# Two-layer transformer with routed experts: the last granule turns of layer 0 placed anew among the first norms of layer 1, and two additions moved from GpSimd to VectorE

### Which function is being tuned?

```python
x = L0_attn_encodings                                  # (32, 256, 128)
x = x + _L0_attn_ref(_layernorm(x), ...)               # 16 heads of 8, causal, softmax, out projection
x = x + _L0_ffn_ref(_layernorm(x), gate, W1, b1, W2, b2)
x = x + _L1_attn_ref(_layernorm(x), ...)
x = x + _L1_ffn_ref(_layernorm(x), gate, w0, w1, wo)

# experts of layer 0 (layer 1: silu(x @ w0) * (x @ w1) in place of the relu)
raw_gate = softmax(x @ gate)                           # 8 experts
mask = one_hot(top_k(raw_gate, 2)).sum(-2)
g = mask * raw_gate; g = g / max(g.sum(-1), 1e-12)
out = sum_e g[e] * (relu(x @ W1[e] + b1[e]) @ W2[e] + b2[e])
```

### What does the change do?

`RAMP_AT` is replaced, and the combines of batches 0 and 1 (`ahead.least` below 2) are done by VectorE at the same slot, before the turn that may stand there. The others stay on GpSimd.

| turn | before (iteration, slot) | after (iteration, slot) |
|---|---|---|
| 68 | 0, 8 | 0, 8 |
| 69 | 0, 9 | 1, 0 |
| 70 | 0, 10 | 1, 2 |
| 71 | 0, 11 | 1, 3 |
| 72 | 1, 1 | 1, 5 |
| 73 | 1, 3 | 1, 7 |
| 74 | 1, 6 | 1, 9 |
| 75 | 1, 7 | 2, 0 |
| 76 | 1, 9 | 2, 2 |

```diff
-RAMP_AT = {(0, 8): 68, (0, 9): 69, (0, 10): 70, (0, 11): 71, (1, 1): 72, (1, 3): 73, (1, 6): 74, (1, 7): 75, (1, 9): 76}
+RAMP_AT = {(0, 8): 68, (1, 0): 69, (1, 2): 70, (1, 3): 71, (1, 5): 72, (1, 7): 73, (1, 9): 74, (2, 0): 75, (2, 2): 76}
...
-                    if slot == 7 and ahead and ahead.exists:
+                    if slot == 7 and ahead and ahead.exists and ahead.least > 1:
...
+                    if slot == 7 and ahead and ahead.exists and ahead.least < 2:
+
+                        after(dve, y_in, ahead, 32, 32, 0)
+                        nc.vector.tensor_tensor(tiles(ahead), tiles(ahead), y_back[:, 0, :, :], ALU.add).then_inc(y_first, 1)
+                        after(dve, y_first, ahead, 1, 1, 0)
+                        nc.vector.tensor_tensor(tiles(ahead), tiles(ahead), y_back[:, 1, :, :], ALU.add).then_inc(combined, 1)
```

### What does the profiler show before the change?

How to read it: one execution, slowest core, us unless ns; L and a number is a source line. 1 busy time by engine, 2 the same in 40 slices (tenths; PEclk the granted TensorE clock), 3 DMA queues, 4 the chain that set the end, 5 groups by cost and what they waited for, 6 DMA issues and landing times.

```text
span 1600.2 us, 47207 instructions
## 1 busy us (share of the span) xinstructions
PE 1484.1 (93%) x12808; PEld 1210.0 (76%) x12809; DVE 1215.7 (76%) x3770; ACT 1066.5 (67%) x2440; POOL 1144.5 (72%) x1652
## 2 busy tenths in 40 slices
PE   3999999999999968999769999999999996999993
PEld 2788878878888757888647777777777774888883
DVE  4788888888888866555447988888888886755556
ACT  4677777777777745666527777777777776555551
POOL 5457777777777757777635788888888876766663
PEclk9999999999999979999969999999999997999997
DMA  3432212222122123333142223222222213243247
GB/s 82 125 110 61 73 58 65 65 61 69 58 70 58 39 82 106 113 102 97 50 117 65 80 81 88 79 86 79 86 79 86 79 56 91 76 120 92 88 154 243
DMA packets 128764, 138.60 MB, mean 87 GB/s; under 512 B 23614, under 2 KB 115660, under 8 KB 128656
## 3 DMA queue, kind: packets, MB, share of 16 engines
q1 hardware_dynamic: 111248, 103.43, 22.9%
q0 software_dynamic: 17408, 33.87, 6.5%
HBM read 46.58 MB, written 42.37 MB: 56 GB/s over the span
## 4 chain that ended last, share of the span: by engine, by line
PE 55%; issue 13%; DVE 10%; POOL 9%; ACT 6%; SPq 4%; DMA 3%; DVEq 1%; POOLq 0%; ACTq 0%
PE ps L936 9%; PE ps L950 8%; PE ps L909 7%; POOL back_dram L688 6%; PE ps L907 5%; DVE neg_max L1231 4%; PE ps L1072 4%; PE ps L1095 4%; SPq L474 3%; PE ps L1000 2%; PE ps L1083 2%; PE ps L984 2%; PE ps L972 2%; PE ps L961 1%; PE ps L1013 1%
## 5 line engine op out<-in xcount | busy, mean ns | idle before, releaser
L736 ACT ACTIVATE probs<-ps 128x512 f32<-128x512 f32 x768 | 454.8, 604 | 140.4 <-PE ps L936 129.6
L1231 DVE TENSOR_REDUCE neg_max<-ps 128x4 f32<-128x512 f32 x768 | 505.3, 682 | 18.0 <-PE ps L909 14.4
L643 POOL TENSOR_SCALAR_AFFINE_SELECT probs<-probs 128x512 f32<-128x512 f32 x512 | 319.5, 639 | 148.7 <-ACT probs L736 142.4
L909 PE MATMUL ps<-kz,q_stack 96*128 96x512 f32 x768 | 425.6, 558 | 0.0
L688 POOL DMA_INDIRECT back_dram<-probs x288 | 283.7, 985 | 129.1 <-issue 107.3
L936 PEld LDWEIGHTS ps<-q_stack,kz 128*128 128x128 f32 x2048 | 334.0, 192 | 55.5 <-ACT probs L736 11.5
L936 PE MATMUL ps<-q_stack,kz 128*128 128x256 f32 (+1 forms) x2048 | 359.0, 278 | 3.1 <-ACT probs L736 1.6
L635 POOL DMA_INDIRECT rows_dram<-x_row,row_at x256 | 261.7, 1022 | 52.7 <-issue 47.8
L950 PE MATMUL ps<-probs,v_pad 128*32 128x256 f32 (+1 forms) x4096 | 219.9, 332 | 5.7 <-POOL probs L643 5.6
L907 PE MATMUL ps<-mask_b,ident_b 128*128 128x512 bf16 x512 | 203.2, 397 | 6.8 <-DMA kz<-halves 5.8
L1095 PE MATMUL ps<-w_down,probs 128*128 x1152 | 163.3, 286 | 23.5 <-ACT probs L832 20.7
(11 more groups left out here) (204 smaller groups left out, 2807.7 us busy)
## 6 DMA issues: line engine op xcount, KB each, us to landing
kz<-halves SPq DMA_DIRECT2D x768, 32.0 KB
q_stack<-halves SPq DMA_DIRECT2D x192, 128.0 KB
probs<-rows_dram SPq DMA_DIRECT2D x144, 130.0 KB
y_back<-back_dram SPq DMA_DIRECT2D x64, 128.0 KB, 2.1
back_dram<-probs POOLq DMA_INDIRECT x288
rows_dram<-x_row,row_at POOLq DMA_INDIRECT x256
kz<-back_dram SPq DMA_DIRECT2D x8, 512.0 KB, 6.6
out<-X SPq DMA_DIRECT2D x8, 512.0 KB, 3.2
```

The source lines that it names most:

```text
L643: nc.gpsimd.affine_select(out=view, in_=view, compare_op=ALU.is_ge, fill=0.0, base=0, pattern=[[0, SLOTS], [1, P]], channel_multiplier=-1) ...
L736: nc.scalar.activation(dst, ps[:, BT[u % 2], :].rearrange("p (c q) -> p c q", q=SEQ if kind < 2 else P), ACT.Exp, scale=SCALE)\
L909: nc.tensor.matmul(bank, q_stack[0:96, b.ring, g, qt * P:(qt + 1) * P], kz[0:96, b.ring, g * SLOTS:(g + 1) * SLOTS, kt * P:(kt + 1) * P], ...
L1231: nc.vector.tensor_reduce(neg_max[:, b.ring, (0, 1, 1)[kind], (0, 0, 1)[kind], g * SLOTS:(g + 1) * SLOTS], ps[:, BS[u % 3], :].rearrange(" ...
```

### How long did it take before?

| What | before |
|---|---|
| time, median of 3 runs | 1605.52 us |
| profiled execution: time, span | 1601.98 us, 1600.2 us |
| PE busy over the span | 1484.1 us (93%) |
| DVE, ACT, POOL busy | 1215.7, 1066.5, 1144.5 us |
| window 700 to 780: PE busy, granted clock | 78.50 of 80 us, 1.00 |
| window 780 to 843: PE busy, granted clock | 39.86 of 63 us, 0.70 |
| window 843 to 1000: PE busy, granted clock | 155.25 of 157 us, 1.00 |
| window 780 to 843: DVE, ACT, POOL busy | 25.14, 19.44, 28.16 us |

### What happened to the run time?

The kernel now needs 0.58% less time.

The kernel after took 1596.07 us, the median of four runs (1595.57 to 1597.05), against 1605.69 us before (four runs, 1604.54 to 1606.3). The ratio is 0.9942, with a 95% interval of 0.993 to 0.9954: 9.6 us less. The profiled execution took 1596.01 us with a span of 1594.2 us.

The account below looks back on a forecast made before the run. TensorE was taken to bound the span, but a chain across engines the layer change. Batch 0's 8 to 9 us plus some 3, less about 1, gave about 10 to 11 us: 1595.0 us, range 1589.5 to 1602.0.

Parts of the forecast that it names:

- The bound: Whole span: TensorE bounds it, but at the turn from layer 0 to layer 1 a chain through several engines does.
- Batch 0 behind one turn instead of four: Batch 0's norm at the layer change: behind one granule turn, at 3.00 us a turn, up to 9 us sooner.
- the new wait: VectorE's adds, moved there from GpSimd: they may cost 1 us.
- Batch 1 takes batch 0's 8 to 9 us and some 3 us more: Batch 1's chain: gains batch 0's 8 to 9 us and some 3 more, its statistics standing behind turn 74, not 76.
- four sends leave the path: GpSimd before batch 1's rstd: two turns' sends, four of 0.98 us, no longer stand on its path.
- About 1 us back: Between batch 1's norm and the first scores: turns 75 and 76 now lie there and cost about 1 us.
- GpSimd's sends between the two rstds: GpSimd between batch 0's and batch 1's rstd: six turns of sends, some 15 us, keep batch 1 from gaining much more.
- The shift reaches the end whole: After the layer change: TensorE is 99% busy from 843 us in unchanged order, so the shift should reach the end.
- The way to the other side: VectorE waits for batch 0's data, turns take over 5 us each, kernel 1609 us; slower by over 0.2% had chance 0.03.

### Why was the prediction right, and where its steps were off?

The main cause is the place of the turns. With the nine turns placed anew and both early adds left on GpSimd the kernel took 1596.16 us, the same as with the whole change (1596.07 us), against 1605.4 us before. With the adds moved and the turns left in place it took 1608.27 us, a ratio of 1.0016 (1.0007 to 1.0026).

**The bound.** The prediction said that TensorE bounds the span but not the change of layers, where a chain of statistics, rstd, norm, projections and SyncE's copies sets the time. It was right. Between 784 and 816 us TensorE was busy for only 16.3 of 32 us before and for 22.1 after, and the whole chain moved, down to the load of layer 1's expert weights on the SyncE queue, which came 10.95 us sooner (814.07 against 825.02).

**Batch 0 behind one turn instead of four: up to 9 us, less 1 us for the new wait.** Batch 0's statistics came 6.4 us sooner, its rstd 7.8, its first SyncE copy 9.0 (0.57 us of each was in the trace before the change acts). The term was right in size: 7.2 us at rstd and 8.4 at the first copy, without the 0.57. The 1 us for the new wait was a fair bound. VectorE waited 2.22 us for the loaded results, and batch 0's rstd came 1.0 us later than with its add on GpSimd; with the whole change but turns 75 and 76 put back in front, the wait was 1.18 us and rstd no later than with the add on GpSimd. With batch 0's add back on GpSimd the kernel took 1597.31 us, so removing the wait brought nothing that can be measured. In that kernel's trace batch 1's rstd came at the same distance from turn 67's last send (26.1 against 26.0 us).

**Batch 1 takes batch 0's 8 to 9 us and some 3 us more, as turns 75 and 76 leave its front.** The sum came out, the parts did not, and that is luck. Batch 1's rstd gained 10.6 us and batch 0's 7.8, so 2.8 us more, as forecast. But with the two turns put back in front of batch 1's statistics, its rstd gained only 5.7 us over the kernel before, where batch 0's gained 8.2: batch 1 does not take over batch 0's gain whole. Taking the two turns away then gave its rstd 4.3 us and the kernel 5.3 us (1601.38 against 1596.07). So the first part was put 2 to 3 us too high and the second 1.3 too low, and 1 us was taken off for a cost that no trace shows (below). These errors cancelled.

The reason was partly wrong too. The prediction said that four sends leave the path between batch 1's statistics and its rstd. When the two turns alone moved, they did: the distance fell from 4.38 to 1.17 us. In the whole change it is 3.87 us, since the sends of turns 73 and 74 stand there instead. What left is the turns' time ahead of the statistics, which came 10.1 us sooner; of the shifts of the two rstds, 5.8 of 7.2 us and 9.5 of 10.0 us were there at the statistics (without the 0.57). With the new order on GpSimd alone, so that rstd no longer stood behind the sends, the kernel took 1604.03 us against 1604.86, 0.8 of the 9.6 us: ScalarE then waited 4.68 us for a row buffer whose send was late.

**About 1 us back, for turns 75 and 76 between batch 1's norm and the first scores.** No trace shows this cost: from batch 1's rstd to the first scores it took 6.15 us before and 5.82 after.

**The terms as a sum.** The prediction added them as if each stood alone. They don't. Turns 75 and 76 moved alone gave nothing that the runs can tell (1604.24 us against 1604.86, ratio 1.0, 0.9984 to 1.0016), and 5.3 us on top of the rest. In the trace where they alone moved, batch 1's statistics waited 5.59 us for its add on GpSimd, which stood behind turn 74's sends, and turn 75 held up TensorE by 6.67 us. How the 5.3 us would split among the other parts was not tried.

**GpSimd's sends between the two rstds.** The prediction held that six turns of sends, some 15 us, keep batch 1 from gaining much more. The two rstds stand 20.95 us apart (775.62 and 796.57), and the last send ends at 796.56. Twelve sends stand between them, 11.7 us of work and some 15 us with the 0.3 us between two of them. GpSimd was also idle for 2.12 us before one send and for 1.29 us before another, the second time waiting for ScalarE, so that the sends were not all of it. Whether fewer sends would bring batch 1 more was not tried.

The Trainium skill, Perfetto Trace Analysis, section "Tensor Engine Instruction (MATMUL, LD_WEIGHTS)", says that "ACT/DVE/GPSIMD are strict FIFO". By that rule what stands ahead of rstd in a stream holds it up even where it has nothing to do with it; this case's trace agrees: rstd at 796.57 starts as the last send ends, and var_eps was there at 793.9.

**The shift reaches the end whole.** The first scores came 10.4 us sooner, after the 0.57 us by which the trace was already ahead, and the medians differ by 9.6 us. That holds within what the runs can tell (the interval of the ratio is 7 to 11 us). The pair of traces differs by only 6.0 us, since the profiled execution of before, at 1601.98 us, was shorter than each of the four timed runs beside it. In that trace the stretch from batch 3's norm to batch 4's, with the same work, took 13.6 us; in the seven other traces, old placement or new, it took 15.3 to 16.5.

**The way to the other side** was a VectorE that waits for batch 0's data and holds up the turns, with 1609 us. With the adds alone moved, something like it happened: VectorE waited 1.23 us, GpSimd idled 1.91 and 2.23 us behind it and the kernel took 1608.27 us. Under the new placement VectorE waited longer, 2.22 us, and yet the turns went on at 2.6 to 4.1 us each and no time was lost that the runs can tell. A likely reason is that batch 0's norm now stands behind one delayed turn and not behind four; no run tests this by itself.

**What stays open.** TensorE's granted clock from 784 to 800 us was 0.79 before and 1.00 after. How much of the shift this gave, and how much the order of the turns by itself, was not separated.

### What carries over to other kernels?

Where one stage drains while the next fills, look for the first item of the new stage and ask what stands ahead of it in each engine's stream; drain work that nobody waits for can stand behind it. Move it on all engines together: here the same order on one engine alone brought 0.8 of 9.6 us, because its late sends then held up another engine through a buffer. And don't price the parts of such a reordering one by one, since one part was worth nothing alone and 5.3 us with the rest.

The same Trainium skill page, section "Optimization Strategy", says that kernels with several regimes may gain from interleaving them; in this kernel both versions interleave two such stretches, and 9.6 us came from how the last nine turns of one are laid into the first iterations of the next. No run here leaves the interleaving out.

### What did the runs show of the hardware?

- The same add of 128x256 float32 from SBUF took 0.74 us on GpSimd and 0.43 us on VectorE, and still the move to the faster engine cost 2.9 us where it stood alone. VectorE waited 1.23 us there for data that had landed by the time GpSimd came to it in the kernel before. The Trainium skill, GPSIMD Engine Reference, section "3.1 Elementwise — side-by-side cycle accounting", has about 1 cycle an element for VectorE and 2.6 for GpSimd; the direction agrees, and the ratio of the two times here is 1.7.
- TensorE's granted clock can stay mostly at its lower level (1.2 of 2.4 GHz) where it works without a gap. In the kernel after it was busy for 2.29 of 4 us at a clock of 0.87, then for the whole of the next 8 us at 0.57:

```profile
824.00:828.00 4.00, 2.29 (x18) 1.81 (x21) 1.24 (x6) 1.20 (x2) 2.89 (x5) 0.87 0.24 78
828.00:836.00 8.00, 8.00 (x57) 6.31 (x50) 4.67 (x11) 3.76 (x9) 4.46 (x8) 0.57 0.32 84
```

  In the kernel before it was busy for 1.83 of 4 us in about the matching stretch, and then had the full clock:

```profile
836.00:840.00 4.00, 1.83 (x25) 1.35 (x24) 2.64 (x8) 0.00 (x0) 3.47 (x7) 1.00 0.41 118
839.00:847.00 8.00, 7.00 (x61) 5.42 (x55) 5.36 (x13) 5.35 (x13) 4.08 (x9) 1.00 0.32 82
```

- What this costs can be read from one stretch with the same work in all traces (121 to 123 matmul records), from batch 3's var_eps to batch 4's. In the trace of before it took 13.6 us at a clock of 1.00 (838.09 to 851.71). In the kernel after it took 15.9 us at 0.79 (827.49 to 843.37), and in the six experiments 15.3 to 16.5 us at 0.74 to 0.81, with old placement and new alike. So it is not the change that lowered it; the trace of before had the better of it. Which level such a stretch gets was not steered in any run; it is the likeliest part of the spread of single executions, but this was not shown.
- Single executions spread widely: 1600.11 to 1610.01 us in ten runs of the kernel with only turns 75 and 76 moved, and 1601.56 to 1609.03 us in the 19 runs of the kernel before beside them. Four runs of the new placement alone lie within 1595.79 to 1596.59 us; that is too few to say that its spread is smaller. Differences of a few microseconds in this ramp need several runs each; one pair of traces misled here by 3.6 us (6.0 against 9.6).
